# Context, keys and values ahead of x and the queries in a gated cross-attention kernel, with half projections moved into both attentions

**Profile.** The page is one execution under the profiler, slowest core; times in us unless marked ns, Lnnn a source line. Parts: engine busy times, 40 slices in busy tenths (PEclk is TensorE's granted clock), DMA queues, the critical chain, the costliest instruction groups (busy, mean ns, idle before and its releaser), DMA issues.

```text
span 424.5 us, 7667 instructions; the slowest of 8 cores (417.2 to 424.5 us)
## 1 busy us (share of the span) xinstructions
PE 390.4 (92%) x3184; PEld 303.7 (72%) x3184; DVE 226.0 (53%) x411; ACT 198.6 (47%) x436; POOL 124.1 (29%) x89
## 2 busy tenths in 40 slices
PE   0779988899999989989999989699999999999996
PEld 0768766666666889756777668478888888888885
DVE  2722158869788534176766554455633633724524
ACT  1452279968686403358877572224431331331210
POOL 4039140343353115420893232202220220210201
PEclk9989999999999999999999999789999999999999
DMA  7992020300000000042000002422233034010002
GB/s 202 168 332 92 0 100 2 102 2 2 2 2 2 2 2 2 2 147 101 3 2 2 2 2 103 195 100 66 103 129 148 5 146 150 0 49 2 0 1 100
DMA packets 5555, 27.26 MB, mean 64 GB/s; under 512 B 848, under 2 KB 848, under 8 KB 3472
## 3 DMA queue, kind: packets, MB, share of 16 engines
q1 hardware_dynamic: 5184, 25.97, 18.1%
q0 software_dynamic: 336, 0.79, 1.0%
HBM read 25.71 MB, written 1.05 MB: 63 GB/s over the span
## 4 chain that ended last, share of the span: by engine, by line
PE 76%; ACT 12%; DMA 5%; DVE 4%; issue 1%; POOL 1%; SPq 0%
PE banks L85 48%; PE banks L1046 5%; PE banks L1018 5%; ACT prob L503 5%; DMA stage<-in_W_q 5%; PE banks L1065 4%; ACT probT L498 4%; PE banks L1209 3%; PE banks L1030 3%; PE banks L1038 2%; PE banks L1212 2%; DVE neg_max L714 1%; PE banks L1255 1%; PE banks L1053 1%; DVE probT L719 1%
## 5 line engine op out<-in xcount | busy, mean ns | idle before, releaser
L85 PE MATMUL banks<-oT,arena 128*128 128x512 f32 (+1 forms) x480 | 101.1, 369 | 0.7 <-ACT prob L663 0.7
L85 PEld LDWEIGHTS banks<-oT,arena 128*128 128x128 f32 x480 | 84.4, 190 | 16.5 <-issue 1.4
L714 DVE TENSOR_REDUCE neg_max<-banks 128x1 f32<-128x512 f32 (+3 forms) x128 | 71.5, 581 | 31.4 <-PE banks L1215 19.1
L503 ACT ACTIVATE prob<-banks,neg_max 128x512 f32<-128x512 f32 (+3 forms) x128 | 77.4, 614 | 7.6 <-DVE neg_max L714 7.4
L1018 PE MATMUL banks<-ident,prob 128*128 128x128 f32 x416 | 56.0, 279 | 3.8 <-ACT probT L498 2.7
L1018 PEld LDWEIGHTS banks<-ident,prob 128*128 128x128 f32 x416 | 44.4, 140 | 20.5 <-ACT probT L498 7.0
L434 POOL TENSOR_TENSOR xT<-prob,xT 128x1024 fp32r<-128x1024 f32 x9 | 21.7, 2410 | 123.4 <-ACT xT L667 123.4
L85 PE MATMUL banks<-arena,xT 128*128 128x512 f32 x216 | 50.3, 389 | 0.0
L498 ACT ACTIVATE probT<-banks 128x512 f32<-128x512 f32 (+3 forms) x64 | 33.3, 521 | 31.8 <-PE banks L1018 31.8
L85 PEld LDWEIGHTS banks<-arena,xT 128*128 128x128 f32 x216 | 40.6, 188 | 8.4
L85 PE MATMUL banks<-xT,arena 128*128 128x256 f32 (+1 forms) x240 | 43.1, 336 | 3.6 <-DVE arena L681 2.2
(11 more groups left out here) (149 smaller groups left out, 446.3 us busy)
## 6 DMA issues: line engine op xcount, KB each, us to landing
stage<-in_experts SPq DMA_DIRECT2D x5, 1024.0 KB, 5.6
v<-in_experts SPq DMA_DIRECT2D x4, 1024.0 KB, 5.6
sums<-in_experts SPq DMA_DIRECT2D x5, 512.0 KB, 3.6
stage<-in_Wq SPq DMA_DIRECT2D x2, 1024.0 KB, 4.9
prob<-in_experts SPq DMA_DIRECT2D x4, 512.0 KB, 3.5
x_tok<-in_x SPq DMA_DIRECT2D x1, 1024.0 KB, 6.2
stage<-in_ctx SPq DMA_DIRECT2D x1, 1024.0 KB, 11.5
prob<-in_W_k SPq DMA_DIRECT2D x2, 512.0 KB, 19.8
```

The costliest lines, as they stand in the source:

```text
L85: last = pe.matmul(out, stationary(a, k), moving(b, k), start=(n == 0), stop=(n == 3 * len(chunks) - 1))
L503: nc.scalar.activation(prob[:, n % 2, h, 0:width], at[:, 0:width], ACT.Exp, bias=neg_max[:, n % 2, h:h + 1], accum_out=exp_sum[:, t, head_ ...
L714: nc.vector.tensor_reduce(neg_max[:, n % 2, h:h + 1], at[:, 0:width], AX_X, ALU.max, negate=True).then_inc(s.max_done, 1)
```

**Starting point.**

| what | value |
|---|---|
| time, 3 runs | 428.38 us median (426.94, 428.38, 438.11) |
| profiled execution, own time | 426.28 us |
| its span, slowest core (2) | 424.5 us; all cores 417.2 to 424.5 |
| granted TensorE clock, cores | 0.988 to 1.0 of full speed |
| busy: PE / DVE / ACT / POOL | 92% / 53% / 47% / 29% |
| chain that ended last | PE 76%, ACT 12%, DMA 5%, DVE 4% |
| x: transfer issued, landed | 0.7 us, 6.9 us |
| context: first transposes | 12.8 us |
| first scores of the first attention | 51.2 us |
| first turned probabilities (L1018) of it | 59.1 us |
| first scores of the second attention | 179.7 us |
| granted clock 272 to 278 us | 0.50 |

**Computes.**

```python
x = x + tanh(g_xattn) * xattn(layernorm(x), ctx)
x = x + tanh(g_ffn) * ffn(layernorm(x))

def xattn(x, mem):                      # 16 heads of 32
    k, v = split(mem @ W_kv)
    q = x @ W_q
    return softmax(q @ k.T * 32 ** -0.5) @ v @ W_proj + b_proj

def ffn(x):
    x = x + attention(rmsnorm(x, w_ln1))   # causal, 16 heads of 64: 32 plain, 32 rotary,
                                           # keys and values from a latent of 64, key rope shared
    xn = rmsnorm(x, w_ln2)
    logits = xn @ Wgate + expert_bias      # 8 experts, the best 2 weighted by softmax
    return x + shared_expert(xn) + sum(comb[e] * expert[e](xn))
# expert(x) = (silu(x @ Wg) * (x @ Wu)) @ Wd, Wg and Wu 512 x 256, Wd 256 x 512
```

**Modification.**

- The transfers are issued in the order context, W_k, W_v, x, W_q (before: x, context, half of W_k, half of W_q, W_v, the other halves). GpSimd's broadcasts of the bias and the two norm weights are issued behind the norm factors of x; the rests of W_v are made in two halves ahead of these.
- TensorE transposes the context, projects all four key groups, then transposes x, then projects the values and three query groups. The first scores come next, then half of the fourth query group; the other half stands behind the first step's transposes. The bank tables are changed to suit.
- Second attention: the first half of query group 2 is projected ahead of the wait for the last row tile, its second half earlier than before; rope sum 4 is done in halves, one ahead of and one inside the first step, and VectorE reads it inside the first step.
- End of the second attention: the reciprocals of the last tile are taken and turned one step's work earlier. The rows are scaled by one operation of VectorE (before: two operations of GpSimd), for all four row tiles. The logits are computed in two halves of 256 columns, the first ahead of the turn of the last rows, and in another bank.

The diff, cut to its core:

```diff
@@ -36,8 +36,8 @@
-A_BANK = dict(k=(4, 6, 4, 6), q=(5, 7, 5, 7), v=(0, 1, 2, 3))
-B_BANK = dict(k=(6, 7, 4, 1), q=(2, 5, 6, 4), v=(2, 3, 0, 1), rope=(1, 3, 0, 5, 7))
+A_BANK = dict(k=(0, 1, 2, 3), q=(4, 5, 6, 7), v=(0, 1, 2, 3))
+B_BANK = dict(k=(6, 4, 1, 2), q=(2, 5, 7, 4), v=(3, 5, 0, 1), rope=(1, 3, 0, 6, 7))
 LAT_BANK, PV_BANK = 4, 7
@@ -257,13 +258,13 @@
     def _(sp):
-        sp.dma_start(x_tok[:], x).then_inc(x_load, 16)
         sp.dma_start(ctx_tok, ctx_in).then_inc(ctx_load, 16)
         for n in range(2):
-            for to, src, done in ((wk_raw, w_k, wk_in), (wq_raw, w_q, wq_in)):
-                sp.dma_start(to[:, 2 * n:2 * n + 2], src[:, 2 * n:2 * n + 2]).then_inc(done[n], 16)
-            if n == 0:
-                sp.dma_start(v[:], w_v).then_inc(wv_in, 16)
+            sp.dma_start(wk_raw[:, 2 * n:2 * n + 2], w_k[:, 2 * n:2 * n + 2]).then_inc(wk_in[n], 16)
+        sp.dma_start(v[:], w_v).then_inc(wv_in, 16)
+        sp.dma_start(x_tok[:], x).then_inc(x_load, 16)
+        for n in range(2):
+            sp.dma_start(wq_raw[:, 2 * n:2 * n + 2], w_q[:, 2 * n:2 * n + 2]).then_inc(wq_in[n], 16)
         sp.dma_start(gate_raw[:], w_gate).then_inc(gate_in, 16)
@@ -300,10 +301,6 @@
     def _(pool):
-        for dst, src in ((tgx[:, 0:1], g_xattn.partition_broadcast(P)), (tgf[:, 0:1], g_ffn.partition_broadcast(P)),
-                         (bias, b_proj.partition_broadcast(P)), (ebias[:], e_bias.partition_broadcast(P)),
-                         (w1[:], w_ln1.partition_broadcast(P)), (w2[:], w_ln2.partition_broadcast(P))):
-            pool.dma_start(dst, src).then_inc(small_in, 16)
         nc.gpsimd.memset(ident[:], 0.0).then_inc(const_ready, 1)
@@ -312,20 +309,27 @@
                                 pattern=[[-1, P]], channel_multiplier=1).then_inc(const_ready, 1)
+        for dst, src in ((tgx[:, 0:1], g_xattn.partition_broadcast(P)), (tgf[:, 0:1], g_ffn.partition_broadcast(P)),
+                         (ebias[:], e_bias.partition_broadcast(P))):
+            pool.dma_start(dst, src).then_inc(small_in, 16)
         pool.wait_ge(fill_ready, 1)
+        for n in range(2):
+            pool.wait_ge(wv_main, n + 1)
+            part = slice(2 * n, 2 * n + 2)
+            nc.gpsimd.tensor_tensor(a_wv[:, 1, part], v[:, part], a_wv[:, 0, part].bitcast(F32),
+                                    ALU.subtract).then_inc(wv_rest, 1)
         pool.wait_ge(veps_ready, 1)
         nc.gpsimd.tensor_tensor(rstd[:], veps[:], mhalf[:], ALU.pow).then_inc(rstd_ready, 1)
-        pool.wait_ge(wv_main, 1)
-        nc.gpsimd.tensor_tensor(a_wv[:, 1], v[:], a_wv[:, 0].bitcast(F32), ALU.subtract).then_inc(wv_rest, 1)
+        for dst, src in ((bias, b_proj), (w1[:], w_ln1), (w2[:], w_ln2)):
+            pool.dma_start(dst, src.partition_broadcast(P)).then_inc(wide_in, 16)
         for g in range(2, G):
-            for main, rest, w, src in ((wk_main, wk_rest, a_wk, wk_raw), (wq_main, wq_rest, a_wq, wq_raw)):
-                pool.wait_ge(main, g + 1)
-                if g == 2:
-                    pool.wait_ge(rest, 2)
-                nc.gpsimd.tensor_tensor(w[:, 1, g], src[:, g], w[:, 0, g].bitcast(F32),
-                                        ALU.subtract).then_inc(rest, 1)
+            pool.wait_ge(wq_main, g + 1)
+            pool.wait_ge(wq_rest, g)
+            nc.gpsimd.tensor_tensor(a_wq[:, 1, g], wq_raw[:, g], a_wq[:, 0, g].bitcast(F32),
+                                    ALU.subtract).then_inc(wq_rest, 1)
+        pool.wait_ge(wide_in, 3 * 16)
         pool.wait_ge(tg_ready, 1)
@@ -404,17 +408,11 @@
-        def b_rows(i):
+        def b_rms_scale(i):
             t = B_TILES[i]
...
                                     ALU.pow).then_inc(rms2_ready, 1)
-            pool.wait_ge(rms2_ready, i + 1)
-            nc.gpsimd.tensor_scalar(normed[:, i % 2], y[:, t], ssq[:, 2, t:t + 1], 1.0, ALU.mult,
-                                    ALU.mult).then_inc(b.row_scaled, 1)
-            pool.wait_ge(b.row_scaled, i + 1)
-            nc.gpsimd.tensor_tensor(normed[:, i % 2], normed[:, i % 2], w2[:], ALU.mult).then_inc(b.row_ready, 1)
-
         for i in range(TT - 1):
@@ -466,32 +464,29 @@
             nc.scalar.activation(ctxT[:, 0, n, :], bank[CTX_TURN_BANK[n]], ACT.Copy).then_inc(ctx_main, 1)
-        wk_main_of(0)
+        for g in range(G):
+            wk_main_of(g)
+        act.wait_ge(wv_in, 16)
+        for n in range(2):
+            nc.scalar.activation(a_wv[:, 0, 2 * n:2 * n + 2], v[:, 2 * n:2 * n + 2], ACT.Copy).then_inc(wv_main, 1)
         for n in range(KC):
...
             nc.scalar.activation(xT[:, 0, n, :], bank[X_TURN_BANK[n]], ACT.Copy).then_inc(x_main, 1)
-        wq_main_of(0)
-        wk_main_of(1)
-        wq_main_of(1)
-        act.wait_ge(wv_in, 16)
-        nc.scalar.activation(a_wv[:, 0], v[:], ACT.Copy).then_inc(wv_main, 1)
-        wk_main_of(2)
-        wq_main_of(2)
-        a_queries(0)
-        wk_main_of(3)
-        wq_main_of(3)
-        act.wait_ge(small_in, 6 * 16)
+        for g in range(G):
+            wq_main_of(g)
+        act.wait_ge(small_in, 3 * 16)
         nc.scalar.activation(tgx[:, 1:2], tgx[:, 0:1], ACT.Tanh)
         nc.scalar.activation(tgf[:, 1:2], tgf[:, 0:1], ACT.Tanh).then_inc(tg_ready, 1)
-        a_queries(1)
-        act.wait_ge(wv_rest, 1)
+        act.wait_ge(wv_rest, 2)
         for t in range(TT):
             v_copy(a, A_BANK, t)
-        a_queries(2)
+        a_queries(0)
+        a_queries(1)
         act.wait_ge(gate_in, 16)
...
         nc.scalar.activation(a_wp[:, 0], wp_raw, ACT.Copy).then_inc(wp_main, 1)
+        a_queries(2)
@@ -563,11 +559,11 @@
         nc.scalar.activation(krb[:], rope_to[0], ACT.Copy, scale=D2 ** -0.5).then_inc(kr_ready, 1)
+        b_queries(2)
         b_keys(2)
...
         v_copy(b, B_BANK, 1)
-        b_queries(2)
         v_copy(b, B_BANK, 2)
@@ -684,6 +680,10 @@
+        turned_rests(ctxT, CTX_TURN_BANK, ctx_main, ctx_rest)
+        for g in range(G):
+            weight_rest(a_wk, wk_raw, wk_main, wk_rest, g)
+        a_keys(0)
         dve.wait_ge(x_load, 16)
@@ -697,14 +697,12 @@
                                     ALU.subtract, ALU.mult).then_inc(xn_ready, 1)
-        turned_rests(ctxT, CTX_TURN_BANK, ctx_main, ctx_rest)
-        weight_rest(a_wk, wk_raw, wk_main, wk_rest, 0)
+        for g in range(1, G):
+            a_keys(g)
         turned_rests(xT, X_TURN_BANK, x_main, x_rest)
-        weight_rest(a_wq, wq_raw, wq_main, wq_rest, 0)
-        weight_rest(a_wk, wk_raw, wk_main, wk_rest, 1)
-        weight_rest(a_wq, wq_raw, wq_main, wq_rest, 1)
-        a_keys(0)
-        a_keys(1)
+        for g in range(2):
+            weight_rest(a_wq, wq_raw, wq_main, wq_rest, g)
+
         dve.wait_ge(const_ready, 4)
@@ -843,13 +839,20 @@
+        def b_rows(i):
+            t = B_TILES[i]
+            if i >= 2:
+                dve.wait_ge(b.row_turned, i - 1)
+            dve.wait_ge(rms2_ready, i + 1)
+            nc.vector.scalar_tensor_tensor(out=normed[:, i % 2], in0=y[:, t], scalar=ssq[:, 2, t:t + 1], in1=w2[:],
+                                           op0=ALU.mult, op1=ALU.mult).then_inc(b.row_ready, 1)
+
         def b_row_rest(i):
...
             b_max(0, h)
-        rope_of(G)
         for n in range(NSTEPS):
@@ -857,7 +860,7 @@
             b_move(n, 1)
-            if g == G - 1:
+            if g == G - 1 and i < TT - 1:
                 recips(b, i, B_TILES[i])
@@ -866,8 +869,14 @@
                 b_max(n + 1, 3)
+            if n == 0:
+                rope_of(G)
+            if n == NSTEPS - 2:
+                recips(b, TT - 1, B_TILES[TT - 1])
             if i and g == 0:
                 tile_output(b, i - 1)
+            if i >= 2 and g == 0:
+                b_rows(i - 2)
             if i >= 2 and g == 1:
@@ -887,10 +896,12 @@
         tile_output(b, TT - 1)
+        b_rows(TT - 2)
         last_output_rest(b, B_TILES[TT - 1])
...
         mean_squares(TT - 1)
+        b_rows(TT - 1)
         b_row_rest(TT - 1)
@@ -968,12 +979,6 @@
             last.then_inc(ctx_turned, 1)
-        for n in range(KC):
-            for t in range(TT):
-                pe.wait_ge(xn_ready, t + 1)
-                last = pe.transpose(bank[X_TURN_BANK[n]][:, t * P:(t + 1) * P], xn[:, t, n * P:(n + 1) * P], ident[:])
-            last.then_inc(x_turned, 1)
-
         def a_project_k(g):
@@ -983,6 +988,14 @@
                       lambda a_, k: xT[:, a_, k, :], range(KC)).then_inc(a.q_sum, 1)
+
+        def a_half_q(half):
+            pe.wait_ge(wq_rest, G)
+            at = slice(half * HALF, (half + 1) * HALF)
+            last = split_sum(pe, bank[A_BANK["q"][G - 1]][:, at], lambda a_, k: a_wq[:, a_, G - 1, k * P:(k + 1) * P],
+                             lambda a_, k: xT[:, a_, k, at], range(KC))
+            if half:
+                last.then_inc(a.q_sum, 1)
@@ -1007,10 +1020,10 @@
         def take_a(*key):
-            return take_place(a, A_PLACE, {4: (a.k_main, 3), 5: (a.q_main, 3), 6: (a.k_main, 4)}, key)
```

(83 more changed lines are left out.)

**Outcome.** Run time went down by 3.0%.

| | before | changed |
|---|---|---|
| time, us | 426.94 and 428.38 | 414.75 median (413.54 to 416.18, 4 runs) |
| ratio | | 0.970, 95% interval 0.964 to 0.976 |
| span of the profiled execution, slowest core | 424.5 (core 2) | 411.7 (core 1) |
| all cores | 417.2 to 424.5 | 409.2 to 411.7 |

The kernel became 3.0% faster. The time is 1.75 us under the low end of the predicted range (416.5).

What follows compares the result with a forecast made beforehand. The prediction took TensorE, busy 92% of the span, to bound the kernel; terms of 0, -1.4, -1.0 and -3.6 were summed to -6, from about 427.5 to 421.5 us, 8 in 10 between 416.5 and 426.5.

Steps and rivals of the forecast that it cites:

- The prologue's term: Start of the kernel: first turned probabilities would come near 59 us, as before (59.1); counted as 0, 3 us either way.
- The filled waits: Second attention: early half of queries 2 fills the entry's wait, -1.4 us; half a rope sum fills the first step's, -1.0.
- The end (-3.6): End of second attention: the wait of 1.72 us goes and logits run faster, with some low clock perhaps left; -3.6 us.
- The way to the other side: Prologue: x lands at 29 us, not 23.5, TensorE idles 10, low clock at the end stays; 430 us, no separate chance.

**Why the direction was right and the time ended under the range.**

**The main cause, as measured.** The change took 12.8 us from the slowest core's span (424.5 to 411.7). Half of it, 6.3 us, comes from the new prologue, and it hangs on where the three wide broadcasts (256 KB each, of one row to 128 partitions) stand. Three runs show this:

- In the kernel before, with nothing changed but these broadcasts issued at 21 to 23 us instead of 2.6, the mean time fell from 426.3 to 421.6 us (ratio 0.989, 0.981 to 0.997), and TensorE reached the first turned probabilities at 53.5 us instead of 57.5 in the mean over the cores.
- With the whole new prologue and nothing else, it reached them at 51.1 us (ratio 0.980, 0.968 to 0.992). The new order of transfers and projections and the filled step are thus worth 2.4 us more there.
- With the whole change but the broadcasts early, TensorE waited 2.0 to 6.2 us for x on all eight cores. The two cores that ran at full clock reached the first turned probabilities at 53.6 and 61.0 us, where the cores of the kernel before had 54.5 to 60.8. As far as two cores can show it, the new order without late broadcasts gains nothing.

The second attention and its end gave 0.989 by themselves (0.975 to 1.003), and on every core their stretches were shorter by the same 1.3, 1.2 and 2.0 us. 0.980 x 0.989 is the 0.970 of the whole.

**Where the old prologue lost its time.** The kernel before, slowest core: ScalarE and then TensorE stand still until W_q has landed.

```profile
22.92 0.63 ACT L457 ACTIVATE arena<-stage 128x512 fp32r<-128x512 f32 x1 [2.82 <-DMA stage<-in_W_q]
24.42 4.40 PE L85 MATMUL banks<-xT,arena 128*128 128x512 f32 x12 [2.20 <-DVE arena L681]
```

The waits for weights ran from 0 to 5.5 us over the eight cores (5.0 and 5.5 on two), and the first turned probabilities came between 54.5 and 60.8 us. With late broadcasts they came between 52.5 and 54.5: the latest core gained 6.4 us, the mean 4.0.

**How the broadcasts cost.** The DMA view from 10 to 20 us of core 2, each queue's packets, MB and share of the engines' time, first of the kernel before and then of the same kernel with the broadcasts late (q1 carries SyncE's loads, q0 GpSimd's broadcasts):

```profile
q1 hardware_dynamic: 244, 0.94, 55.1%
q0 software_dynamic: 239, 0.71, 38.1%
```

```profile
q1 hardware_dynamic: 548, 2.53, 101.7%
q0 software_dynamic: 9, 0.00, 0.1%
```

Means over the eight cores, 10 to 20 us:

| transfers and projections | broadcasts | loads, MB | broadcasts, MB | share of q0 |
|---|---|---|---|---|
| old order | early | 1.31 | 0.70 | 43% |
| old order | late | 2.65 | 0.00 | 0% |
| new order | early | 1.82 | 0.69 | 36% |
| new order | late | 3.22 | 0.00 | 1% |

In both orders 0.7 MB of broadcasts cost the loads 1.3 to 1.4 MB: the broadcasts had 36 to 43% of the engines' time, and at the rate that they had without broadcasts the loads would have moved 1.1 to 1.2 MB in it (an estimate from the table). So most of the loss is that share of time, and the broadcasts moved less in it than loads would have. Why their packets take so much time for their bytes no run here shows. The Trainium skill, "DMA: Bandwidth & Descriptors", section "Queues, rings and completion order", says that each DMA engine takes turns between the queues that have work for it, a packet at a time; by that rule a later issue on another queue is served beside what was queued first, and not behind it. The trace agrees: the broadcasts' q0 had its 38% while q1 had megabytes outstanding.

**The prologue's term (put at 0, with 3 us either way) is the step that failed.** It was 6.3 us on the slowest core. The order of the argument was right: what counts is when x has been normed against when the keys are done. Both were misplaced. x was put at 23.5 us and its norming at 30, and the keys' end near 25. x was in at 19.9 on the slowest core, its norming was done at 26.4 and the keys at 27.9, so TensorE waited for nothing. The transposes of x ended at 29.6 instead of 33 (3.4 of the 6.3 us), and from there to the first turned probabilities TensorE took 23.1 us instead of the 26 of the sum (the other 2.9): the 4 us of idle time and the 1.5 to 3 us of low clock behind it, which the sum charged, weren't there. Both are real where x is late: with the broadcasts put back early one core waited 6.2 us for x, ran the transposes in 4.41 us instead of 1.91, and came 8.3 us late. The prediction saw that the broadcasts delay x, but took 2.7 us for them. In the new order they delayed the start of x's statistics by 6.2 us in the mean (25.3 instead of 19.1). With this term at 0, a gain of over 2% had been given a chance of only 0.31.

**What counts once x is in time.** The keys' start sets the rest, and with it the context's place: its transposes began at 7.1 us instead of 12.1 in the mean over the cores. With x put ahead of it again, they began at 11.4 and everything behind came 4 us later in the mean (the time rose by 2.2 us).

**The filled waits (-1.4 and -1.0) were right.** The early half projection at the entry won 1.3 us, the half rope sum in the first step 1.2. Not foreseen: between step 2 of the second attention and the first expert the slowest core gave 0.6 us back (8.8 us ahead, then 8.2), and another core 1.9. The change has VectorE scale the rows inside these steps and reorders the end of the attention; which of the two costs this was not tested.

**The end (-3.6) was near, and is a sum of two unlike terms.** On the slowest core it was 4.3 us. Of this 2.0 us came on every core (9.65 to 7.66 us for the stretch at full clock: the wait of 1.7 filled, and a little of the next) and 2.3 is the clock. In the kernel before the logits took 5.28 us on cores 2 and 7, 4.33 on core 4 and 2.93 to 2.95 on the other five, behind the same idle time of 1.7 and 1.5 us; so a term of 3.6 fits only because the slowest core was one of the three. In two other kernels with this same end (the new prologue alone, and the late broadcasts alone) 7 of 8 cores took 4.1 us or more. With the logits in one piece behind shorter idle time (0.43 and 1.41 us) five of eight still fell and took 4.50; with half of them moved ahead of the turn (0 and 1.41) none did, on 24 cores of three kernels. Since the chip's time is that of its slowest core, a fall on any core that is late anyway costs in full. The Trainium skill, "TensorE: Matmul & The Clock Gate", section "Part 1: The HAM clock gate", says that how many matmuls of one and the same kernel run at the low clock at its start varies from run to run. Taken to hold behind idle time too, the rule lets equal cores of one execution differ, and the trace agrees with 2.93 beside 5.28 us for the same twelve matmuls.

**The way to the other side** (x at 29 us, TensorE idle for 10, 430 us) names the right mechanism: the changed order with early broadcasts put x at 27.9 on one core, TensorE idled 6.2 us, and the core's span was 420.0.

**An expectation that fell.** It was expected that late broadcasts alone would win little in the old order. They won 4.7 us (mean 426.3, then 421.6): the old order too was fed late, by W_q instead of x. The run had them at 21 to 23 us, behind W_q's first half and W_v, so it shows what their absence from those 21 to 23 us is worth.

**What to carry to other kernels.**

Ask of every small transfer that is issued at the start when its data is first used: three 256 KB broadcasts, of which the first was used at 35.5 us in the changed kernel, held up the loads that TensorE waited for. Moving three lines won 4.0 us at the end of the old prologue, and the reordering 2.4 more with them moved. When a new order puts a tensor late, estimate its landing from what else the queues carry in the new order and not from the old order's times, and look at all cores: the old order's waits ran from none to 5.5 us, and the slowest core sets the time. Work that can run ahead of a short wait of TensorE may be worth more than that wait: 1.7 us filled here brought 2.0 us, and 4.3 on a core whose clock would have fallen.

**What the runs showed of the hardware.**

- Broadcasts of one row to 128 partitions slowed the other queue by about twice their own bytes: in 10 us 0.70 MB of them beside 1.31 MB of loads, against 2.65 MB of loads without them (old order); 0.69 beside 1.82, against 3.22 (new order). Means of eight cores.
- The granted clock behind the same idle time of TensorE (1.7 and 1.5 us, apart by 0.6 us of work) fell to half on 3, 7 and 7 of eight cores in three kernels and stayed full on the others. Behind 0.43 and 1.41 us it fell on five of eight, behind 1.41 us alone on none of 24.
- Once TensorE is the limit, a shift early in the kernel stayed whole to its end: 8.3 us at 61 us were 8.3 us at 420 on one core, and 4.0 us at 55 us were 4.1 in the mean span. The ratios of the two parts of the change (0.980 and 0.989) multiply to that of the whole (0.970), though the interval of each is wider than 0.02.
